# Layer 3's first pair loaded during layer 2, and unread products and split waits in the last pair of layer 1

## The diff under test

End of layer 1: in the two last steps, products that nobody reads (`keep_running`, into a free bank, of operands that are there) stand ahead of five of TensorE's waits, 10, 6, 12, 8 and 8 of them in order of time; and the three split products (attention, the first two of the hidden layer, next) run their passes over the upper parts before they wait for the lower ones. Layer 3: the inputs of pair 0 are loaded at the end of layer 2's experts, into the buffers of the expert weights and new ones on the other side of the memory; VectorE makes the marks and all lower parts of pair 0 first and then the constants (`setup`); the marks and the parts of pair 1 move later in the first step; TensorE no longer waits for the constants at the start.

```diff
+            def upper_products(out, factors):
+                for i, (w, x) in enumerate(factors):
+                    mm(out, w[:, 0, :], x[:, 0, :], i == 0, False)
+                    mm(out, w[:, 1, :], x[:, 0, :], False, False)
+
+            def lower_products(out, factors):
+                for i, (w, x) in enumerate(factors):
+                    m = mm(out, w[:, 0, :], x[:, 1, :], False, i == len(factors) - 1)
+                return m
+
+            LAST = (8, 10, 6, 12, 8)
+
+            def keep_running(times):
+                for _ in range(times):
+                    mm(bank[0][:], mean_r[:], wfc[:, 0, 0:N], True, True)
...
+                    if j is None:
+                        keep_running(LAST[0])
+                        pe.wait_ge(eo_ready, KD * l + KD)
+                        for o in range(KD):
+                            upper_products(bank[6 + o][:], parts[o])
+                        pe.wait_ge(lo_ready, LOS * l + 3 * KD)
+                        for o in range(KD):
+                            lower_products(bank[6 + o][:], parts[o]).then_inc(nx_done, 1)
...
+                if n is None and j is not None:
+                    keep_running(LAST[1])
                 if j is not None:
                     pe.wait_ge(sq_ready, (KD + 1) * (j + 1))
...
+                    if n is None:
+                        keep_running(LAST[2])
                     pe.wait_ge(rdiag_ready, j + 1)
...
+                if n is None and j is not None:
+                    keep_running(LAST[3])
                 if j is not None:
                     pe.wait_ge(xn_ready, KD * j + KD)
-                    pe.wait_ge(lo_ready, LOS * j + 2 * KD)
+                    if n is not None:
+                        pe.wait_ge(lo_ready, LOS * j + 2 * KD)
...
+                    if n is None:
+                        for o in range(KD):
+                            upper_products(bank[6 + o][:], parts[o])
+                        pe.wait_ge(lo_ready, LOS * j + 2 * KD)
+                        for o in range(KD):
+                            lower_products(bank[6 + o][:], parts[o]).then_inc(at_done, 1)
...
+                    if n is None:
+                        keep_running(LAST[4])
+                        pe.wait_ge(xa_ready, XA * j + KD + 1)
+                        pe.wait_ge(w_lo, 2 * PIECES * j + PIECES)
...
+                        for c in range(2):
+                            upper_products(bank[c][:], parts[c])
+                        pe.wait_ge(xa_ready, XA * j + XA)
+                        for c in range(2):
+                            lower_products(bank[c][:], parts[c]).then_inc(h1_done, 1)
...
 # experts, SyncE
+            sp.wait_ge(l3["idx_in"], 16)
+            sp.wait_ge(bw_done, 2 * E)
+            sp.wait_ge(w2lo_ready, HC * E)
+            load_pair_of_layer_3(sp, t, scratch, l3, 0)
...
 # layer_3, GpSimd
-                if is_first(f):
-                    for piece in range(PIECES):
-                        lower_results(f, piece)
...
 # layer_3, ScalarE: both upper_results(f + 1, q) of the first step, moved behind the copy that keeps x3
-                if ahead:
+                if ahead and not is_first(f):
                     upper_results(f + 1, 0)
...
+                if is_first(f):
+                    for q in range(Q):
+                        upper_results(f + 1, q)
...
 # layer_3, VectorE
                 if is_first(f):
                     places_to_ones(f)
+                    lower_first_results(0)
+                    lower_first_results(1)
+                    setup()
...
-                if f is not None and not is_last(f):
+                if f is not None and not is_first(f) and not is_last(f):
                     places_to_ones(f + 1)
...
                 front(lower_input)
+                if is_first(f):
+                    places_to_ones(f + 1)
...
 # layer_3, TensorE
-            pe.wait_ge(setup_v, 6)
...
+                if is_first(f):
+                    pe.wait_ge(setup_v, 6)
```

More of the change, by code:

```diff
@@ L59, in build @@
             keep["y_all"] = hold.sb("y_all", [P, NP, Q, (E // 2) * D])
+            keep["right"] = make_holder(nc, whole, side="right")
+            keep["w1e"] = hold.sb("w1e", [P, KD * HID])
+            keep["w2e"] = hold.sb("w2e", [P, HC * D])
             keep["l3"] = dict(
@@ L837, in body @@
                 if l is not None:
[L838 to L842, removed]
+                    parts = [[(next_w[:, :, k * D + o * P:k * D + (o + 1) * P], eo_part[:, :, k, :]) for k in range(KD)] for o in range(KD)]
+                    if j is None:
[6 more added lines that the diff above has]
+                            lower_products(bank[6 + o][:], parts[o]).then_inc(nx_done, 1)
+                    else:
+                        pe.wait_ge(eo_ready, KD * l + KD)
+                        pe.wait_ge(lo_ready, LOS * l + 3 * KD)
+                        for o in range(KD):
+                            split_products(bank[6 + o][:], parts[o]).then_inc(nx_done, 1)
                 if is_first(n):
@@ L923, in body @@
                         pe.wait_ge(pt_ready, l + 1)
-                    for o in range(KD):
-                        m = split_products(bank[6 + o][:], [(attn_w[:, :, k * D + o * P:k * D + (o + 1) * P], xn_part[:, :, k, :]) for k in range(KD)])
-                        m.then_inc(at_done, 1)
+                    parts = [[(attn_w[:, :, k * D + o * P:k * D + (o + 1) * P], xn_part[:, :, k, :]) for k in range(KD)] for o in range(KD)]
+                    if n is None:
+                        for o in range(KD):
+                            upper_products(bank[6 + o][:], parts[o])
+                        pe.wait_ge(lo_ready, LOS * j + 2 * KD)
+                        for o in range(KD):
+                            lower_products(bank[6 + o][:], parts[o]).then_inc(at_done, 1)
+                    else:
+                        for o in range(KD):
+                            split_products(bank[6 + o][:], parts[o]).then_inc(at_done, 1)
                 if n is not None:
@@ L930, in body @@
                 if j is not None:
[L931 to L934, removed]
+                    if n is None:
+                        keep_running(LAST[4])
+                        pe.wait_ge(xa_ready, XA * j + KD + 1)
+                        pe.wait_ge(w_lo, 2 * PIECES * j + PIECES)
+                        parts = [[(w1[:, :, k * HID + c * P:k * HID + (c + 1) * P], xa_part[:, :, k, :]) for k in range(KD)] for c in range(2)]
+                        for c in range(2):
[3 more added lines that the diff above has]
+                            lower_products(bank[c][:], parts[c]).then_inc(h1_done, 1)
+                    else:
+                        pe.wait_ge(xa_ready, XA * j + XA)
+                        pe.wait_ge(w_lo, 2 * PIECES * j + PIECES)
+                        hidden1(j, 0)
+                        hidden1(j, 1)
                     if n is not None:
@@ L982, in layer_2 @@
         w = dict(
-            w1e=h.sb("w1e", [P, KD * HID]),
-            w2e=h.sb("w2e", [P, HC * D]),
+            w1e=keep["w1e"],
+            w2e=keep["w2e"],
             w2hi=h.sb("w2hi", [P, HC, D], F32R),
@@ L1005, in layer_2 @@
         passed_on.close()
-        experts(nc, t, keep, w)
+        right = keep["right"]
+        keep["l3"].update(
+            slot=right.sb("slot", [P, 1]),
+            idx=right.sb("idx3", [1, B], I32),
+            x2=keep["w2e"][:, 0:TILES * D],
+            places=keep["w1e"][:, :].rearrange("p (q n) -> p q n", q=Q),
+            aw1=right.sb("aw1", [P, Q, KD * A3]),
+            aw2=right.sb("aw2", [A3 + 1, Q, D]),
+            ab1=right.sb("ab1", [A3, Q]),
+            gamma=keep["w2e"][:, TILES * D:(TILES + Q) * D].rearrange("p (q d) -> p q d", q=Q),
+            beta=keep["w2e"][:, (TILES + Q) * D:(TILES + 2 * Q) * D].rearrange("p (q d) -> p q d", q=Q),
+            idx_in=right.sem("idx3_in"),
+            const_in=right.sem("const3_in"),
+            x2_in=right.sem("x2_in"),
+            pl_in=right.sem("pl_in"),
+            a_in=right.sem("a_in"),
+            ln_in=right.sem("ln_in"),
+        )
+        experts(nc, t, scratch, keep, w)
 def choose_and_gather(nc, t, scratch, keep, w):
@@ L1224, in _, with experts @@
                         nc.tensor.matmul(bank[6 + half][:], shift[:], bw[0:LR, half * 512:(half + 1) * 512], start=True, stop=True).then_inc(up_done, 1)
-def experts(nc, t, keep, w):
+def experts(nc, t, scratch, keep, w):
     with ExitStack() as ctx:
@@ L1281, in _ @@
             sp.dma_start(raw, t["L3_ffn_w1"].rearrange("p (a n) -> p a n", a=2 * Q)).then_inc(raw_in, 16)
+            sp.dma_start(l3["slot"][:], t["slot"]).then_inc(l3["const_in"], 16)
+            sp.dma_start(l3["idx"][:], t["itok_B_0_8"].rearrange("(o n) -> o n", o=1)).then_inc(l3["idx_in"], 16)
             with sp.Fori(1, E) as expert:
@@ L1509, in _, with load_pair_of_layer_3 @@
             weigh_last(E // 2 - 1, 2 * PARTS - 1)
```

(52 more changed lines are left out.)

## The program it belongs to

```python
# layer 1, feed-forward
mu = mean(flat); var = mean((flat - mu) ** 2)
xn = (flat - mu) * rsqrt(var + 1e-05) * ln_scale + ln_bias
x_attn = xn @ attn_w.T + attn_b + flat
h = gelu(einsum('mend,edh->menh', xe, w1) + b1)      # xe: x_attn, one expert for each pair of sequences
...                                                  # eo = h @ w2 + b2
x2 = flat + gelu(eo @ next_w.T + next_b)

# layer 2: experts choose their tokens; each expert's results are put back to the tokens' places
# layer 3, conditioning: adapter of the language, layer norm; then eight-bit linear, convolution, SiLU, linear
h = relu(x @ W1[lang] + b1[lang]) @ W2[lang] + b2[lang]
x = layernorm(x + h) * gamma[lang] + beta[lang]
```

## The kernel as it stood

| | |
|---|---|
| median of three runs | 1352.4 us (1347.86 to 1353.61) |
| profiled execution | 1355.39 us, its span 1353.6 us |
| TensorE busy | 1193.4 us (88%) |
| VectorE busy | 957.0 us (71%) |
| last pair of layer 1 | 560 to 640 us of the span |
| granted TensorE clock, 560 to 575 us | 0.84 |
| 575 to 585 us | 0.50 |
| 585 to 597 us | 0.66 |
| 597 to 617 us | 1.00 |
| 617 to 640 us | 0.72 |
| 1000 to 1038 us (layer 3's first front) | 0.67 |
| groups of six 512-column products, 597 to 614 us | one starts every 1.40 us |

### Profiler output for the unedited kernel

How to read it: one execution, slowest core, us unless ns; L and a number is a source line. 1 busy time by engine, 2 the same in 40 slices (tenths; PEclk the granted TensorE clock), 3 DMA queues, 4 the chain that set the end, 5 groups by cost and what they waited for, 6 DMA issues and landing times. The chain is left out here.

```text
span 1353.6 us, 18826 instructions
## 1 busy us (share of the span) xinstructions
PE 1193.4 (88%) x6002; PEld 922.1 (68%) x6002; DVE 957.0 (71%) x1870; ACT 639.1 (47%) x1152; POOL 317.4 (23%) x280
## 2 busy tenths in 40 slices
PE   2889999999999999775488899999965999999995
PEld 2557777777767677553257778888964777878873
DVE  6867787868686867251868875555545789999875
ACT  2134444444445454432464455555643566656552
POOL 1130504040404131212134133333312111111000
PEclk9889999999999999877669999999986999999997
DMA  6121121212121202000221111110023222223100
GB/s 219 43 63 63 63 79 62 78 62 78 62 78 62 78 17 79 16 1 16 73 89 63 69 63 63 62 62 31 1 75 97 71 64 64 74 75 84 36 16 31
DMA packets 54823, 84.07 MB, mean 62 GB/s; under 512 B 12236, under 2 KB 45020, under 8 KB 50420
## 3 DMA queue, kind: packets, MB, share of 16 engines
q1 hardware_dynamic: 47840, 75.12, 17.7%
q10 hardware_dynamic: 6932, 8.30, 1.8%
HBM read 74.75 MB, written 8.65 MB: 62 GB/s over the span
## 5 line engine op out<-in xcount | busy, mean ns | idle before, releaser
L1491 DVE TENSOR_TENSOR hid_lo<-hid,hid_hi 128x512 fp32r<-128x512 f32 x128 | 93.9, 737 | 99.9 <-ACT hid_hi L1402 99.6
L1401 ACT ACTIVATE hid<-bank 128x512 f32<-128x512 f32 x128 | 76.4, 597 | 130.3 <-PE bank L1327 130.3
L1344 PE MATMUL bank<-w2hi,hid_hi 128*128 128x256 f32 x512 | 130.3, 287 | 4.3 <-ACT hid_hi L1402 4.3
L1986 PE MATMUL bank<-hc_part,taps 128*128 128x512 f32 x504 | 132.5, 407 | 0.0
L1344 PE MATMUL bank<-w2lo,hid_hi 128*128 128x256 f32 x512 | 128.8, 284 | 0.0
L421 ACT ACTIVATE hid<-bank 128x512 f32<-128x512 f32 x64 | 38.2, 596 | 166.5 <-PE bank L769 165.2
L769 PE MATMUL bank<-hg_part,wproj 128*128 128x512 f32 x384 | 111.1, 422 | 4.0 <-DVE hg_part L605 2.7
L1986 PEld LDWEIGHTS bank<-hc_part,taps 128*128 128x128 f32 x504 | 93.3, 190 | 23.3 <-issue 3.2
L1344 PEld LDWEIGHTS bank<-w2hi,hid_hi 128*128 128x128 f32 x512 | 98.2, 192 | 15.4 <-ACT hid_hi L1402 7.6
L769 PE MATMUL bank<-du_part,wfc 128*128 128x512 f32 x384 | 104.9, 414 | 0.6 <-DVE wfc L611 0.6
L769 PE MATMUL bank<-xa_part,w 128*128 128x512 f32 x384 | 101.0, 402 | 4.5 <-DVE xa_part L743 4.2
(11 more groups left out here) (261 smaller groups left out, 2637.1 us busy)
## 6 DMA issues: line engine op xcount, KB each, us to landing
w1raw<-in_L_ffn_w SPq DMA_DIRECT2D x8, 1024.0 KB, 4.8
w2raw<-in_L_ffn_w SPq DMA_DIRECT2D x8, 1024.0 KB, 4.8
w1e<-in_L_ffn_w SPq DMA_DIRECT2D x8, 1024.0 KB, 4.8
w2e<-in_L_ffn_w SPq DMA_DIRECT2D x8, 1024.0 KB, 4.8
places_b<-places SPq DMA_DIRECT2D x32, 256.0 KB, 4.8
xc<-in_xp SPq DMA_DIRECT2D x16, 258.0 KB, 4.0
xu<-in_xp SPq DMA_DIRECT2D x16, 256.0 KB, 3.3
xd<-in_xp SPq DMA_DIRECT2D x16, 256.0 KB, 3.5
```

The lines of the kernel that those rows point to most:

```text
L1344: nc.tensor.matmul(sums_of(place, i), hid_hi[:, g % 2, i * P:(i + 1) * P], wpart[:, c, :], start=c == 0 and i % 2 == 0 and wpart is w2hi, ...
L1401: nc.scalar.activation(hid[:, g % 2, :], bank[g % 2][:], ACT.Gelu_apprx_tanh)
L1491: nc.vector.tensor_tensor(hid_lo[:, g % 2, :], hid[:, g % 2, :], hid_hi[:, g % 2, :].bitcast(F32), ALU.subtract).then_inc(lo_ready, 1)
L1986: return nc.tensor.matmul(out, lhsT, rhs, start=start, stop=stop)
```

## A guess before measuring

The prediction took the chain to run through TensorE's waits, with TensorE slow after each. Layer 1's 9.5 us and layer 3's net 5.8 us sum to 15.3 us, giving 1337 us, range 1331 to 1344.

## Measured

The kernel now needs 1.0% less time.

The changed kernel took 1337.1 us (median of four runs, 1336.4 to 1337.9), the kernel before 1351.4 us (median of four, 1347.9 to 1353.6; a fourth run brought it 1.0 us under the median of three): a ratio of 0.9899, 95% interval 0.9884 to 0.9914, so 14.3 us less. The profiled execution took 1336.4 us, its span is 1334.6 us.

What follows compares the result with a forecast made beforehand.

Steps and rivals of the forecast that it cites:

- The strongest way to no gain: Layer 1: clock drops to 1.2 GHz, 44 unread products take 18.8 us in 11.9 us of waits; about 1349 us.
- Layer 1's sum: Last pair of layer 1: gains add to 11.4 us, counted as 9.5 as the clock may fall in a gap.
- The variance sums: Last pair of layer 1: the variance sums lose about 1 us of their time.
- The spread of rstd: Last pair of layer 1: the spread of rstd loses about 1 us of its time.
- The attention products: Last pair of layer 1: upper parts start 1.3 us earlier and run at full pace, gaining 3.6 us.
- The hidden products: Last pair of layer 1: the first hidden products gain 1.8 us.
- the next products: Last pair of layer 1: upper parts start 1.4 us earlier, at full pace, gaining about 4 us.
- Layer 3's put_back: Layer 3's beginning: with pair 0's inputs there, put_back starts near 1002.9 instead of 1009.4, gaining 6.5 us.
- the move of pair 1's work: Layer 3 before the norm: second marks leave, worth about 1.4 us; GpSimd's later lower parts cost about 2 us.
- the marks that leave the norm's way: Layer 3: the second marks, 3.3 us on VectorE, leave the stretch before the norm, worth about 1.4 us.
- the small power that queues behind GpSimd's lower parts: Layer 3: pair 1's lower parts, 5.0 to 5.85 us, begin later, ahead of the norm's power; cost about 2 us.
- Both sums reach the end: Nothing behind either stretch depends on absolute time, so the gains of layers 1 and 3 reach the end: 15.3 us.

## Looking back

### Why the prediction was right, and where a step of it was wrong

**The size and the direction held.** 1337 us was forecast and 1337.1 measured, 14.3 us less by the medians, where 15.3 was forecast; with a fourth run the kernel before came to 1351.4 us and not the 1352.4 from which the forecast counted. The main cause is in layer 1: TensorE at 2.4 GHz instead of 1.2 GHz in the last pair's short bursts, and their earlier starts, 8.9 us of the 15.2 us in the two traces. With layer 3's part alone the kernel took 1345.6 us, so layer 1's part is worth 8.5 us. The rest is in layer 3: its first products, which put layer 2's results back in their places (`put_back`), no longer wait for a load and start 6.8 us earlier in the layer.

**The clock, as forecast.** The granted clock from 567 to 589 us was 1.00, where it had been 0.50 to 0.66 from 575 to 597 us, and twelve products took 3.0 to 3.1 us instead of 4.6 to 5.5. The strongest way to no gain, unread products at low clock that overrun the waits, did not come. It was not empty: with the split waits taken out (TensorE waits for the lower parts before any pass), twelve unread products began at low clock and took 4.0 us. The Trainium skill's page "TensorE: Matmul & The Clock Gate", section "Why this matters for your kernels", advises against long idle gaps between bursts of products. By that rule the trace agrees: no wait from 567 to 589 us was longer than 1.23 us, and the clock stayed full. Short gaps alone were not enough in every trace: without the split waits the clock fell behind a gap of 0.99 us and eight one-column products.

**Layer 1's sum, 9.5 us forecast, 8.9 measured; its terms moved.** The variance sums were to bring 1 us and brought 0.2: they did end sooner, but GpSimd was still in a 5.43 us power of pair 6's scores and could not begin rstd before 572.88. The spread of rstd brought 1.0, as forecast. The attention products were counted at 3.6 us and brought 2.5: their start was freed at 579.7 by ScalarE's 0.56 us copy of the gate's probabilities, not by the upper parts. The hidden products brought 1.6 of 1.8, the next products 3.7 of 4. The forecast's terms added up to 11.4 us, of which it took off 1.9 because the clock might fall in a gap. No such fall came here; that allowance happened to cover the 0.8 and 1.1 us by which the terms of the variance sums and the attention products were too large. That the time came out to a tenth is luck.

**Which half of layer 1's change did it: both, and they overlap.** Without the unread products the kernel took 1341.3 us, without the split waits 1340.9 us, without either 1345.6. Taking out one half loses 4.2 or 3.8 us by the medians, and 3.2 us in the traces of this stretch; taking out both loses 8.5 and 9.0. Without the unread products the spread and the attention products fell back (2.08 and 5.46 us), as did the variance sums (1.87 us for eight); the hidden and next products ran at full clock behind 1.57 and 2.51 us of idle time, where they had been slow behind 2.83 and 4.01. There the earlier start already holds the clock. The forecast counted on the unread products for that.

**Layer 3's put_back, 6.5 us forecast, 6.8 measured.** The marks and two lower parts on VectorE, as priced, ended the wait 2.8 us into the layer, where it had been 9.6.

**The step that failed: the move of pair 1's work.** The forecast took +1.4 us for the marks that leave the norm's way and -2 us for the small power that queues behind GpSimd's lower parts. Both sizes were met: from the residual to the norm's statistics it took 1.4 us less than before, and from the statistics to the normalization 2.0 us more. What was wrong is what the move was credited with. The 1.4 us come from the early load, which lets the marks run before GpSimd starts: at their old place they took 1.41 us, not 3.28. And the 2 us have a second cause that the forecast did not have. The power did queue, and began when GpSimd's parts ended, at 1006.6 us; but two VectorE operations also stood still for about 1 us each while those parts ran beside them, and VectorE was ready for the normalization at 1008.1, 0.3 us behind the power's end at 1007.8. By these rows each of the two alone would have held it up by 1.6 us or more (an estimate), and no run separates them. With the power put first neither was in the way, and the normalization started 2 us earlier; but its own four operations then met the parts and took 5.50 us instead of 1.68, and the kernel 1337.7 us. With the parts back ahead of the adapter no operation stood still, the stretch from the residual to the normalization took 11.9 us instead of 13.9, and the kernel 1335.1 us. So the change gave back about 2 us that an unchanged order would have kept.

The Trainium skill's page "SBUF — State Buffer", section "Who interferes with whom", says that a VectorE operation with two inputs in SBUF, or in a two-port mode, and a GpSimd operation that reads SBUF exclude each other for a whole instruction. By that rule the trace agrees: `scalar_tensor_tensor` with both tensors in SBUF took 1.30 to 1.48 us beside GpSimd and 0.47 alone, while the additions that read one of their two tensors from a bank kept their 0.69 us.

**"Both sums reach the end": nearly.** 15.2 us in the stretches, 14.3 by the medians. Single executions of the same code differ by more: the second pipeline step, which the change leaves alone, was 3.5 us shorter in the trace of after than in that of before, the read of the probabilities landed 2.1 us sooner, and the last 32 products took 6.35 us against 5.39.

### What to carry to other kernels

Where TensorE works in short bursts between waits, price each burst at the clock that its row shows. Here both an earlier start and work in the wait kept that clock up; try the earlier start first, since it shortens the gap and adds no work. Once a load comes earlier, look again at every order that was chosen around its late landing, and keep two-input VectorE operations on the path away from GpSimd's element-wise work: putting GpSimd's power first only changed which of them stood still. Before counting a faster step, look who else the next engine is serving.

### What the runs showed of the hardware that was not expected

- In waits of 1.57 and 2.51 us the clock, full when they began, stayed full (the twelve products behind them took 3.07 and 3.08 us); around waits of 2.83 and 4.01 us, full when they began too, it fell (4.58 and 5.46 us). The first of each pair came behind slow products that had only just brought the clock back, the second behind 20 us at full clock.
- With the same 10 and 6 unread products and eight one-column ones ahead of it, the spread of rstd ran at full clock in four traces (1.12 or 1.13 us) and not in the one without the split waits (2.08 us), where the clock fell with TensorE at work.
- Beside GpSimd's subtraction of 512 columns (1.23 us each alone) VectorE's 256-column operations with two SBUF inputs kept step with it, 1.30 to 1.48 us each instead of 0.47, and GpSimd's four took 5.67 us instead of 4.92. A four-column `tensor_scalar` took 1.10 us instead of 0.17.
